# Query projection inside the state space phase, column groups in its tail, chunked normalisations

## The chip, the core and the metric

One program runs on one core of a Trainium2 chip: TensorE (matmuls, in traces PE, its weight loads PEld), VectorE (DVE), ScalarE (ACT), GpSimd (POOL) and SyncE (SP), whose queue issues nearly all DMAs. The metric is the device time of one execution in microseconds, as the median of several runs.

## What is computed

The reference is a two-layer perceiver block over 512 tokens of width 512 and 8192 context rows of width 384, all in float32. Cut to its skeleton:

```python
def reference(x, ctx, ...):                                  # x 512 x 512, ctx 8192 x 384
    x = x + cross_attention(layernorm(x), ctx)               # 16 heads of 64: q = ln(x) @ w_q, k, v from ctx
    x = x + kl_attention(layernorm(x))
    x = x + ternary_ffn(layernorm(x))
    x = x + film_block(layernorm(x), ctx)                    # top-k attention, S4D convolution, then:
    #   xt = x_text + y
    #   h  = gelu(layernorm(xt, g_ffn, b_ffn) @ W1 + b1) @ W2 + b2
    #   return layernorm(xt + h, g_norm_out, b_norm_out)
    x = x + causal_attention(layernorm(x))                   # begins with a second layernorm: ln_w, ln_b
    x = x + experts(layernorm(x))
    return x
```

The S4D convolution needs the spectrum of a kernel K that depends on weights only: K[d, l] = 2 Re sum_n dC[d, n] exp(dtA[d, n] l). The program factors exp(a l) for l = 32 i + c into a "right" factor (32 values of c) and a "left" factor (16 values of i), so that K for one channel d is a 64-state product of 128 x 32 by 128 x 16 (real and imaginary parts stacked on the partitions).

## The kernel before

The program is a chain of phases (class Phase, L61). Each opens its buffers and semaphores and ends in a barrier over all engines, so work of one phase doesn't run under another. Inside a phase every engine has its own instruction list, written out by hand, in order; engines meet only at semaphores (wait_ge, then_inc). Chain (L29) makes VectorE wait for its own last result. The order of phases is: state space spectrum, split, cross attention heads, output, KL attention, ternary feed-forward, top-k attention, film and convolution, feed-forward, causal attention, experts.

**State space spectrum** (state_space_spectrum, L1046). VectorE and ScalarE turn the parameters into `both`, TensorE transposes it (L1364), VectorE copies it to `par`. Then a loop of 16 rounds (two halves h of 256 channels, eight rounds each) makes the factors: VectorE computes angles (L1291 to L1295), ScalarE their sines (L1175), VectorE multiplies (L1299 to L1319). Woven into the rounds is work for the context: ScalarE and VectorE split blocks of 512 context rows into a bf16 high and low part (L1182, L1323), SP loads and stores them, TensorE projects the keys of the top-k attention (L1375), ScalarE copies them out, GpSimd's queue stores them. When the factors of a half are ready, TensorE runs the K stage: 64 channels per group, four groups per half, one 128x32 by 16 matmul for each channel (two instructions each, as they are f32), all written to partitions 0 to 31 of PSUM (L1399):

```python
for d in range(DG):
    e = q * DG + d
    ins = pe.matmul(ps[0:SR, 2 * u + d // 32, (d % 32) * SL:(d % 32 + 1) * SL],
                    right[h][:, :, e], left[h][:, :, e], start=True, stop=True)
```

ScalarE copies each group to K with four copies (take_k, L1190), two groups of banks alternate, and a Fourier matmul (L1415) makes the spectrum, which is copied out (L1202, L1329) and stored to DRAM (kspec, L1146). The first half's K stage lies inside the rounds; the second half's comes after all rounds.

**Split** (cross_queries, L255, phase name "split"). Normalises X, transposes it, projects the queries of the 16 heads in eight blocks (L289: four f32 matmuls of 128x512, two instructions each), copies them to qT, and splits the weights w_k and w_v of the cross attention into bf16 high and low parts (L297, L298, L312, L313). The heads phase (cross_heads, L319) reads all of these.

**Feed-forward** (cross_ffn, L2001). SP first loads five rows broadcast to all partitions, then b1, w1 and w2 (4 MB each). VectorE normalises all four token tiles, multiplies by g_ffn and adds b_ffn over the whole of Y; TensorE transposes; VectorE copies the result in one piece; then 64 matmuls with w1 (L2042) and 64 with w2 (L2049). After the last output tile VectorE takes statistics, normalises, scales, shifts and adds to X, for all four tiles in each instruction or group.

**Causal attention** (causal_attention, L2097). The same shape at its start: rows and weights are loaded, X is normalised, the result is normalised a second time (L2275, L2276), scaled by ln_w and shifted by ln_b, transposed, copied, and projected (L2170). Its tri and identb casts stand between.

## Time and profile before

| | us |
|---|---|
| median of 3 runs (lowest, highest) | 3747.19 (3744.49, 3750.26) |
| profiled execution, device time | 3747.58 |
| its span | 3745.8 |
| TensorE busy | 3198.0 (85%) |
| VectorE busy | 2407.5 (64%) |
| ScalarE busy | 1822.2 (49%) |
| mean granted TensorE clock | 0.905 |

Durations below come from the one profiled execution. A view by groups gives busy time and the mean length of one instruction; matmuls overlap, so busy time over count is the pace, and the mean length is longer than it. A view in order of time gives start and length of each instruction or merged run of them, and in brackets how long its engine had been idle and who ended that.

### The profile page before, as it was taken

Reading aid. Unit: us, or ns where it says so; the run is one execution under the profiler, and the core shown is the slowest. Engines: PE = TensorE matmul, PEld = TensorE weight load, DVE = VectorE, ACT = ScalarE, POOL = GpSimd, SP = SyncE. Lnnn points to the kernel's source line nnn. Section 1 sums busy time; section 2 is a strip of 40 time slices with the busy share of each in tenths; the row PEclk is TensorE's granted clock in tenths of the full one; section 3 lists DMA queues with packets and bytes.
Section 4 is the critical chain, followed back from the end, with each engine's and each line's share of the span. In section 5 each row is a group of like instructions: output and inputs, shape, how many; then the busy total and the mean of one; then the engine's idle time right before and its main releaser. Section 6 shows DMA issues by size and latency. Waiting matters only on the chain. (4 is left out here: it accounts for less than half of the span.)

```text
span 3745.8 us, 67889 instructions
## 1 busy us (share of the span) xinstructions
PE 3198.0 (85%) x24194; PEld 1790.5 (48%) x24194; DVE 2407.5 (64%) x3743; ACT 1822.2 (49%) x2454; POOL 279.9 (7%) x171
## 2 busy tenths in 40 slices
PE   3778999999999999999984688778788869889998
PEld 1563565656565656565652333333343434444433
DVE  7935878787978787888865677877634133521222
ACT  5514767676768676767642356656500102401111
POOL 1200000000000000000000023523500000000000
PEclk7668999999999999999997787777799979989999
DMA  4533313040404041312230143333450220068998
GB/s 137 177 112 112 96 46 117 26 136 7 155 0 145 17 128 34 110 53 92 71 115 14 48 133 110 122 130 119 133 213 10 94 105 0 4 246 314 402 402 328
DMA packets 148242, 451.01 MB, mean 120 GB/s; under 512 B 16940, under 2 KB 37933, under 8 KB 146677
## 3 DMA queue, kind: packets, MB, share of 16 engines
q1 hardware_dynamic: 145908, 444.53, 33.9%
q0 software_dynamic: 2176, 4.33, 0.4%
q8 instruction: 105, 1.72, 0.2%
q14 instruction: 53, 0.43, 0.0%
HBM read 408.83 MB, written 20.05 MB: 114 GB/s over the span
## 5 line engine op out<-in xcount | busy, mean ns | idle before, releaser
L706 DVE TENSOR_TENSOR xh_prob_low<-xh_prob 128x1024 bf16<-128x1024 f32 x512 | 625.6, 1225 | 178.3 <-ACT xh_prob L600 178.3
L600 ACT ACTIVATE xh_prob<-xh_ps 128x1024 f32<-128x1024 f32 x512 | 522.9, 1024 | 272.8 <-PE xh_ps L506 260.9
L503 PE MATMUL xh_ps<-xh_v_parts,xh_prob 128*128 (+1 forms) x4096 | 422.0, 220 | 0.3 <-DVE xh_prob_low L706 0.3
L506 PE MATMUL xh_ps<-xh_v_parts,xh_prob_low 128*128 (+1 forms) x4096 | 409.0, 192 | 0.0
L491 PE MATMUL xh_ps<-xh_q_high,xh_k_parts 128*128 128x512 bf16 x1024 | 389.2, 380 | 14.4 <-ACT xh_q_low_max L593 10.2
L503 PEld LDWEIGHTS xh_ps<-xh_v_parts,xh_prob 128*128 128x128 bf16 x4096 | 367.9, 97 | 57.9 <-DVE xh_prob_low L706 0.4
L506 PEld LDWEIGHTS xh_ps<-xh_v_parts,xh_prob_low 128*128 128x128 bf16 x4096 | 362.1, 98 | 57.5
L493 PE MATMUL xh_ps<-xh_q_low_max,xh_k_high_one 128*128 128x512 bf16 x1024 | 389.0, 380 | 0.0
L575 ACT CAST xh_prob<-xh_ps 128x1024 bf16<-128x1024 f32 x384 | 375.7, 1014 | 27.1 <-PE xh_ps L482 22.2
L445 PE MATMUL xh_ps<-xh_ctx,xw_wk 128*128 128x512 bf16 x1152 | 277.3, 387 | 38.3 <-DVE xh_k_parts L652 27.4
L460 PEld LDWEIGHTS xh_ps<-xw_wv,xh_ctx 128*128 128x128 bf16 x4608 | 266.6, 100 | 54.2 <-issue 54.2
L460 PE MATMUL xh_ps<-xw_wv,xh_ctx 128*128 128x128 bf16 x4608 | 287.2, 223 | 0.0
L674 DVE TENSOR_TENSOR xh_prob<-xh_prob 128x1024 bf16<-128x1024 bf16 x360 | 246.2, 688 | 26.5 <-ACT xh_prob L575 15.6
L1586 PE MATMUL tk_ps<-tk_keys,tk_qs 33*128 33x512 f32 x512 | 180.9, 818 | 85.8 <-ACT tk_scores L1640 75.8
L1723 POOL TENSOR_TENSOR tk_acc<-tk_acc,tk_kept 128x1024 f32<-128x1024 f32 x96 | 225.8, 2360 | 354.2 <-DVE tk_kept L1795 354.2
L1610 PE MATMUL tk_ps<-tk_ctx,tk_accT 128*128 128x384 f32 x640 | 250.5, 545 | 0.0
L1735 DVE MAX8 tk_cand<-tk_scores 128x8 f32<-128x256 f32 x512 | 178.6, 412 | 41.2 <-ACT tk_scores L1640 41.2
L445 PEld LDWEIGHTS xh_ps<-xh_ctx,xw_wk 128*128 128x128 bf16 x1152 | 105.1, 98 | 204.0 <-issue 88.9
L482 PE MATMUL xh_ps<-xh_k_parts,xh_q_high 64*128 64x512 bf16 x1024 | 158.9, 389 | 41.1 <-DVE xh_tmax L665 31.1
L1610 PEld LDWEIGHTS tk_ps<-tk_ctx,tk_accT 128*128 128x128 f32 x640 | 129.9, 211 | 126.7 <-issue 68.0
L1664 ACT ACTIVATE tk_ps<-tk_scores,tk_small 128x512 f32<-128x512 f32 x256 | 166.6, 683 | 45.5 <-DVE tk_kept L1795 32.4
L652 DVE TENSOR_TENSOR xh_k_parts<-xh_ps,xh_k_parts 64x512 bf16<-64x512 f32 x256 | 176.3, 689 | 15.7 <-ACT xh_k_parts L562 10.2
(456 smaller groups left out, 4307.2 us busy)
## 6 DMA issues: line engine op xcount, KB each, us to landing
xh_ctx<-ctx_parts SPq DMA_DIRECT2D x132, 768.0 KB, 4.3
tk_ctx<-ctxN SPq DMA_DIRECT2D x80, 768.0 KB, 4.3
moe_wg<-E_rg SPq DMA_DIRECT2D x24, 2048.0 KB, 22.6
moe_wu<-E_ru SPq DMA_DIRECT2D x24, 2048.0 KB, 19.0
moe_wd<-E_rd SPq DMA_DIRECT2D x24, 2048.0 KB, 21.7
tk_keys<-topk_keys SPq DMA_DIRECT2D x132, 132.0 KB
xh_k_high_one<-xh_k_parts SPq DMA_DIRECT2D x256, 64.0 KB, 2.0
ssm_context<-ctxT SPq DMA_DIRECT2D x16, 768.0 KB, 5.7
```

What stands on the lines that cost most here:

```text
L445: ins = pe.matmul(ps[:, 0, :], wk[:, w, c, pr * P:(pr + 1) * P], ctxb[u][:, a, c, :], start=(c == 0 and a + w == 0), stop=(c == VC - 1 and ...
L460: ins = pe.matmul(ps[:, v_bank(b), g * P:(g + 1) * P], ctxb[b % NCB][:, a, c, g * P:(g + 1) * P], wv[:, w, c, pr * P:(pr + 1) * P], start= ...
L491: pe.matmul(ps[:, 2 + 2 * (u % 2) + h, :], k1[h][:, bass.ds(gt * P, P)], q1[h][:, :], start=True, stop=False)
L493: ins = pe.matmul(ps[:, 2 + 2 * (u % 2) + h, :], k2[h][:, bass.ds(gt * P, P)], q2[h][:, :], start=False, stop=True)
L503: pe.matmul(ps[:, b, at:at + 2 * XE + 1], phigh[u][:, h, t * P:(t + 1) * P], vv[:, gt, h, 0:2 * XE + 1], start=(first and at == 0), stop=F ...
L506: ins = pe.matmul(ps[:, b, at + XE:at + 2 * XE + 1], plow[u][:, h, t * P:(t + 1) * P], vv[:, gt, h, XE:2 * XE + 1], start=False, stop=last ...
L575: act.copy((rcopy if b else runner)[g - 1], ps[:, bank:bank + 2, :]).then_inc(rough_copied, 1)
L600: act.activation(prob[u][:, :, :], ps[:, 2 + 2 * (u % 2):4 + 2 * (u % 2), :], ACT.Exp, scale=XSCALE).then_inc(p_ready, 1)
L674: dve.tensor_tensor(runner[g - 1], runner[g - 1], rcopy[g - 1], ALU.max).then_inc(copy_used, 1)
L706: dve.tensor_tensor(plow[u][:, :, :], prob[u][:, :, :], phigh[u], ALU.subtract).then_inc(p_low, 1)
L1610: ins = pe.matmul(ps[:, ca_bank, 0:DV], accT[:, 4 * k + i, :], cn[k % 4][:, i, :], start=(k == 0 and i == 0), stop=(k == PT - 1 and i == 3))
L1723: pool.tensor_tensor(acc[:, g * GW:(g + 1) * GW], acc[:, g * GW:(g + 1) * GW], kept[g % 2][:, :], ALU.add).then_inc(added, 1)
```

## The change

- The phase "split" is gone. Its normalisation of X is now the first VectorE work of the state space phase; TensorE transposes chunk by chunk, ScalarE copies the chunks, and three query blocks are made ahead of the transposes of `both`, one behind them, and four after the first two key blocks. ScalarE copies all eight out: three before the rounds, one in round 0, four in round 2. As the buffers that hold them are those of the left factors, SP stores the queries to DRAM and reads them back into qT when the first half of K is done. Buffers are shared: wq lies where left magnitudes are later, Y and YT in the unused half of a right factor, the f32 weights w_k in a right factor that is done with, and w_v in the angles.
- The weights w_k and w_v are loaded late (after half of K, and after the last factor) and split by ScalarE and VectorE between the last K copy and the last spectrum copies.
- In the second half of the K stage channel d writes to partitions 32 (d mod 4) and up, so that four column groups of the array alternate. The copy out is split: ScalarE takes two of the four groups, VectorE two, in eight quarter-size copies each.
- Feed-forward: scale and shift are applied while the transposed chunks are copied, per partition, so that Y isn't passed over twice; w1 is loaded in four quarters, the first ahead of all else; b_out is added to X early; the last normalisation runs tile by tile as output tiles come.
- Causal attention: the second normalisation is folded into the first's scale (on 128x4 values), scale and shift go into the chunked copies, w_q is loaded first, and the casts come after.

```diff
+    def fold(self, dve, link, turn=1):
+
+        dve.wait_ge(self.std_ready, turn)
+        link(dve.reciprocal(self.rstd[:, :], self.std[:, :]))
+        link(dve.tensor_tensor(self.again[:, :], self.rstd[:, :], self.rstd[:, :], ALU.mult))
+        link(dve.tensor_tensor(self.again[:, :], self.again[:, :], self.mv[:, :, 1], ALU.mult))
+        dve.tensor_scalar(self.std[:, :], self.again[:, :], EPS, None, ALU.add).then_inc(self.var_ready, 1)
+
+    def normalise_folded(self, dve, link, src, dst, turn):
+        dve.wait_ge(self.std_ready, turn)
+        link(dve.reciprocal(self.again[:, :], self.std[:, :]))
+        link(dve.tensor_tensor(self.rstd[:, :], self.rstd[:, :], self.again[:, :], ALU.mult))
+        for t in range(NT):
+            ins = dve.tensor_scalar(dst[:, t, :], src[:, t, :], self.mv[:, t, 0:1], self.rstd[:, t:t + 1],
+                                    ALU.subtract, ALU.mult)
+        return ins
+
+
+def transpose_chunks(pe, ps, src, ident, turned):
+
+    for c in range(DC):
+        for t in range(NT):
+            ins = pe.transpose(ps[:, c, t * P:(t + 1) * P], src[:, t, c * P:(c + 1) * P], ident[:, :])
+        ins.then_inc(turned, 1)
...
-            cross_queries(nc, io, X, ident, wk, wv, qT)
+            room = pw.sb("weights", [P, 2, VC * XH * XE])
+            wk, wv = [room[:, k, :].bitcast(BF16).rearrange("p (w c n) -> p w c n", w=2, c=VC) for k in range(2)]
+            state_space_spectrum(nc, io, kspec, ident, ctx_hl, topk_keys, X, qT, q_dram, room, wk, wv)
...
+        wq = flat[:, 0:DC * XH * XE].rearrange("p (c n) -> p c n", c=DC)
+        Y = right[1][:, SR // 2:3 * SR // 4, :].rearrange("p c d -> p (c d)").rearrange("p (t d) -> p t d", t=NT)
+        YT = right[1][:, 3 * SR // 4:SR, :].rearrange("p c d -> p (c d)").rearrange("p (t d) -> p t d", t=DC)
+        w32 = [right[0][:, SR // 2:SR // 2 + 12, :].rearrange("p c d -> p (c d)"),
+               turns[:, :, :, :].rearrange("p u c d -> p (u c d)")[:, 0:VC * XH * XE]]
+        staged = left[1][:, :, :].rearrange("p c d -> p (c d)").rearrange("p (n t) -> p n t", n=PAIRS)
...
+            sp.dma_start(wq, io["L0_w_q"].rearrange("(c p) n -> p c n", p=P)).then_inc(wq_loaded, 16)
...
+            for u in range(2):
+                store_parts(u, u)
+                sp.wait_ge(keys_done, u + 1)
+                load_context(2 + u, u)
+            sp.wait_ge(q_out, PAIRS)
+            sp.dma_start(q_dram, staged).then_inc(q_stored, 16)
+            with sp.Fori(1, NGB // 2 - 1) as g:
                 for u in range(2):
                     store_parts(2 * g + u, u)
                     sp.wait_ge(keys_done, 2 * g + u + 1)
                     load_context(2 * g + 2 + u, u)
+            sp.wait_ge(k_done, HD // DG)
+            sp.dma_start(w32[0].rearrange("p (c n) -> p c n", c=VC),
+                         io["L0_w_k"].rearrange("(c p) n -> p c n", p=P)).then_inc(w_loaded[0], 16)
+            sp.wait_ge(q_stored, 16)
+            sp.dma_start(qT[:, :, :], q_dram).then_inc(q_back, 16)
+            store_parts(NGB - 2, 0)
+            sp.wait_ge(factors, 4)
+            sp.dma_start(w32[1].rearrange("p (c n) -> p c n", c=VC),
+                         io["L0_w_v"].rearrange("(c p) n -> p c n", p=P)).then_inc(w_loaded[1], 16)
+            store_parts(NGB - 1, 1)
             for u in range(2):
-                store_parts(NGB - 2 + u, u)
                 sp.wait_ge(parts_stored[u], 16 * (NGB // 2))
+            sp.wait_ge(q_back, 16)
...
+                act.wait_ge(y_turned, c + 1)
+                act.copy(YT[:, c, :], ps[:, c, :]).then_inc(yT_ready, 1)
...
+            def take_k_half(g):
+
+                act.wait_ge(k_done, g + 1)
+                for e in range(2):
+                    for c in range(4):
+                        ins = act.copy(K[SR * c:SR * (c + 1), :, g * DG:(g + 1) * DG].rearrange("p i (b q e) -> p e i b q", b=2, e=4)[:, e, :, :, :],
+                                       ps[SR * e:SR * (e + 1), 2 * (g % 2):2 * (g % 2) + 2, :].rearrange("p b (q e i c) -> p e c i b q", e=4, i=4, c=4)[:, e, c, :, :, :])
+                ins.then_inc(k_out, 1)
...
+            for n in range(3):
+                take_queries(n)
             act.wait_ge(par_ready, 1)
             right_magnitudes(0, range(SR))
             for m in range(2 * ROUNDS):
                 sines(m)
+                if m == 0:
+                    take_queries(3)
+                if m == 2:
+                    for n in range(4, PAIRS):
+                        take_queries(n)
...
-                take_k(g)
+                take_k_half(g)
+            act.wait_ge(factors, 4)
+            for k, part in enumerate((x_wk, x_wv)):
+                act.wait_ge(w_loaded[k], 16)
+                act.copy(part[:, 0, :, :], w32[k].rearrange("p (c n) -> p c n", c=VC)).then_inc(w_high, 1)
...
+            ln.normalise(dve, link, X, Y).then_inc(y_ready, 1)
...
+                    if h:
+                        dve.wait_ge(q_stored, 16)
...
+            for g in range(4, NDG):
+
+                dve.wait_ge(k_done, g + 1)
+                for e in range(2, 4):
+                    for c in range(4):
+                        ins = dve.tensor_copy(K[SR * c:SR * (c + 1), :, g * DG:(g + 1) * DG].rearrange("p i (b q e) -> p e i b q", b=2, e=4)[:, e, :, :, :],
+                                              ps[SR * e:SR * (e + 1), 2 * (g % 2):2 * (g % 2) + 2, :].rearrange("p b (q e i c) -> p e c i b q", e=4, i=4, c=4)[:, e, c, :, :, :])
+                ins.then_inc(k_out_high, 1)
+            for k, part in enumerate((x_wk, x_wv)):
+                dve.wait_ge(w_loaded[k], 16)
+                dve.wait_ge(w_high, k + 1)
+                dve.tensor_tensor(part[:, 1, :, :], w32[k].rearrange("p (c n) -> p c n", c=VC), part[:, 0, :, :], ALU.subtract)
...
+            pe.wait_ge(y_ready, 1)
+            transpose_chunks(pe, ps, Y, ident, y_turned)
+
+            def queries(n):
+                for c in range(DC):
+                    ins = pe.matmul(ps[:, q_bank(n), :], wq[:, c, n * P:(n + 1) * P], YT[:, c, :],
+                                    start=(c == 0), stop=(c == DC - 1))
+                ins.then_inc(q_done, 1)
+
+            pe.wait_ge(yT_ready, DC)
+            pe.wait_ge(wq_loaded, 16)
+            for n in range(3):
+                queries(n)
...
+            queries(3)
...
+            for b in range(2):
                 project_keys(b)
+            pe.wait_ge(par_ready, 2)
+            for n in range(4, PAIRS):
+                queries(n)
+            for b in range(2, 9):
+                project_keys(b)
+            pe.wait_ge(q_out, PAIRS)
...
+                    if g >= 6:
+                        pe.wait_ge(k_out_high, g - 5)
...
-                        ins = pe.matmul(ps[0:SR, 2 * u + d // 32, (d % 32) * SL:(d % 32 + 1) * SL],
-                                        right[h][:, :, e], left[h][:, :, e], start=True, stop=True)
+                        rows = slice(SR * (d % 4), SR * (d % 4 + 1)) if h else slice(0, SR)
+                        ins = pe.matmul(ps[rows, 2 * u + d // 32, (d % 32) * SL:(d % 32 + 1) * SL],
+                                        right[h][:, :, e], left[h][:, :, e], start=True, stop=True, skip_group_check=True)
...
+            load_w1(0)
+            for n, r in cols.items():
+                sp.dma_start(r[:, :], io["F1_" + n]).then_inc(col_loaded, 16)
+            sp.dma_start(b1[:, :], io["F1_b1"]).then_inc(col_loaded, 16)
+            for q in range(1, 4):
+                load_w1(q)
...
+                    if n == 0:
+                        pe.wait_ge(yT_ready, c + 1)
...
+                act.wait_ge(ln.var_ready, t + 2)
+                act.activation(ln.std[:, t:t + 1], ln.std[:, t:t + 1], ACT.Sqrt).then_inc(ln.std_ready, 1)
...
-            link(dve.tensor_tensor(Y[:, :, :], Y[:, :, :], over_tokens(rows["g_ffn"]), ALU.mult))
-            dve.tensor_tensor(Y[:, :, :], Y[:, :, :], over_tokens(rows["b_ffn"]), ALU.add).then_inc(y_ready, 1)
-            dve.wait_ge(turned, 1)
-            dve.tensor_copy(YT[:, :, :], ps[:, 0:4, :]).then_inc(yT_ready, 1)
+            ln.normalise(dve, link, xt, Y, 1).then_inc(y_ready, 1)
+            dve.wait_ge(col_loaded, 16 * 3)
+            for c in range(DC):
+                dve.wait_ge(turned, c + 1)
+                dve.tensor_scalar(YT[:, c, :], ps[:, c, :], cols["g_ffn"][:, c:c + 1], cols["b_ffn"][:, c:c + 1],
+                                  ALU.mult, ALU.add).then_inc(yT_ready, 1)
+            dve.wait_ge(row_loaded, 16 * 3)
+            dve.tensor_tensor(X[:, :, :], X[:, :, :], over_tokens(rows["b_out"]), ALU.add)
...
-            ln.stats(dve, link, xt)
-            link(ln.normalise(dve, link, xt, Y, 2))
-            link(dve.tensor_tensor(Y[:, :, :], Y[:, :, :], over_tokens(rows["g_out"]), ALU.mult))
-            link(dve.tensor_tensor(Y[:, :, :], Y[:, :, :], over_tokens(rows["b_out"]), ALU.add))
-            dve.tensor_tensor(X[:, :, :], X[:, :, :], Y[:, :, :], ALU.add)
+                link(dve.bn_stats(ln.bn[:, t, :], xt[:, t, :]))
+                link(dve.bn_aggr(ln.mv[:, t, :], ln.bn[:, t, :]))
+                dve.tensor_scalar(ln.std[:, t:t + 1], ln.mv[:, t, 1:2], EPS, None, ALU.add).then_inc(ln.var_ready, 1)
+                dve.wait_ge(ln.std_ready, t + 2)
+                link(dve.reciprocal(ln.rstd[:, t:t + 1], ln.std[:, t:t + 1]))
+                link(dve.tensor_scalar(Y[:, t, :], xt[:, t, :], ln.mv[:, t, 0:1], ln.rstd[:, t:t + 1],
+                                       ALU.subtract, ALU.mult))
+                link(dve.tensor_tensor(Y[:, t, :], Y[:, t, :], rows["g_out"][:, :], ALU.mult))
+                dve.tensor_tensor(X[:, t, :], X[:, t, :], Y[:, t, :], ALU.add)
...
+            load_w(0)
+            for n, r in lnc.items():
+                sp.dma_start(r[:, :], io["A1_" + n]).then_inc(col_loaded, 16)
+            sp.dma_start(bqk[:, :, :], io["A1_b_qk"]).then_inc(row_loaded, 16)
+            load_w(1)
...
-            link(ln.normalise(dve, link, X, Y, 1))
-            ln.stats(dve, link, Y)
-            link(ln.normalise(dve, link, Y, Y, 2))
-            dve.wait_ge(row_loaded, 16 * 6)
+            ln.fold(dve, link, 1)
+            ln.normalise_folded(dve, link, X, Y, 2).then_inc(y_ready, 1)
+            dve.wait_ge(col_loaded, 16 * 2)
+            for c in range(DC):
+                dve.wait_ge(turned, c + 1)
+                dve.tensor_scalar(YT[:, c, :], ps[:, c, :], lnc["ln_w"][:, c:c + 1], lnc["ln_b"][:, c:c + 1],
+                                  ALU.mult, ALU.add).then_inc(yT_ready, 1)
+            dve.wait_ge(row_loaded, 16 * 4)
             dve.tensor_copy(tri[:, :], tri32[:, :])
-            dve.tensor_copy(identb[:, :], ident[:, :])
-            link(dve.tensor_tensor(Y[:, :, :], Y[:, :, :], over_tokens(rows["ln_w"]), ALU.mult))
-            dve.tensor_tensor(Y[:, :, :], Y[:, :, :], over_tokens(rows["ln_b"]), ALU.add).then_inc(y_ready, 1)
-            dve.wait_ge(turned, 1)
-            dve.tensor_copy(YT[:, :, :], ps[:, 0:4, :]).then_inc(yT_ready, 1)
+            dve.tensor_copy(identb[:, :], ident[:, :]).then_inc(tri_ready, 1)
```

## Rows read from the trace of the kernel before

**Rows 1.** Stretch by engine, state space loop: stretch, length, busy (count), clock, DMA

```profile
36.00:211.00 175.00, 114.92 (x688) 71.88 (x687) 172.99 (x204) 109.50 (x171) 39.77 (x68) 0.69 0.48 163
```

**Rows 2.** Groups by line, 206 to 262 us: busy, mean ns, idle before

```profile
L1399 PE MATMUL ssm_ps<-ssm_left,ssm_right 128*32 128x16 f32 x512 | 33.7, 225 | 7.5 <-DVE ssm_left L1319 7.5
...
L1415 PE MATMUL ssm_ps<-ssm_both,ssm_early 128*128 128x256 f32 x64 | 15.9, 414 | 1.6 <-ACT ssm_both L1195 1.6
...
L1195 ACT COPY ssm_both<-ssm_ps 32x256 f32<-32x256 f32 x16 | 5.8, 365 | 35.3 <-PE ssm_ps L1399 35.2
```

**Rows 3.** Order in time, split phase and start of the next: start, length

```profile
269.08 0.40 SPq L277 DMA_DIRECT2D split_wq<-L_w_q  x1
...
274.66 3.67 PE L128 MATMUL split_ps<-ident,split_y 128*128 128x128 f32 x16 [13.60 <-DVE split_y L119]
...
280.72 30.53 PE L289 MATMUL split_ps<-split_yT,split_wq 128*128 128x512 f32 x64 [2.38 <-DVE split_yT L309]
...
284.58 2.75 ACT L297 CAST xw_wk<-split_w 128x3072 bf16<-128x3072 f32 x1 [12.13 <-DMA split_w<-L_w_v]
...
290.01 3.36 DVE L312 TENSOR_TENSOR xw_wk<-split_w,xw_wk 128x3072 bf16<-128x3072 f32 x1 [9.35 <-ACT xw_wv L298]
...
312.56 2.11 SPq L404 DMA_DIRECT2D xh_ctx<-ctx_parts  x4
```

**Rows 4.** Order in time, start of the state space phase

```profile
6.61 1.28 ACT L1153 ACT_TABLE_LOAD   x1 [6.61 <-PEq L2701]
...
12.00 0.26 DVE L1237 TENSOR_SCALAR ssm_early<-ssm_early,ssm_dt 128x64 f32<-128x64 f32 x1 [12.00 <-ACT ssm_dt L1153]
...
16.83 0.42 ACT L1155 ACTIVATE ssm_early<-ssm_early 128x256 f32<-128x256 f32 x1 [4.95 <-DVEq L1250]
...
31.61 3.67 PE L1364 MATMUL ssm_ps<-ident,ssm_both 128*128 128x128 f32 x16 [31.61 <-DVE ssm_both L1278]
```

**Rows 5.** TensorE inside the K stage: stretch, length, busy (count), granted clock, DMA

```profile
153.20:156.20 3.00, 3.00 (x47) 1.00 0.88 316
157.20:160.20 3.00, 3.00 (x49) 0.50 0.00 1
```

**Rows 6.** Groups by line and shape, TensorE, whole span

```profile
L2505 PE MATMUL moe_ps<-moe_wu,moe_xeT 128*64 128x512 f32 x384 | 87.7, 598 | 0.0
...
L2452 PE MATMUL moe_ps<-moe_yT,moe_wu 128*128 128x512 f32 x64 | 28.8, 592 | 0.0
...
L2497 PE MATMUL moe_ps<-moe_sel,moe_xs_parts 128*128 128x64 bf16 x800 | 27.7, 193 | 0.0
...
L2212 PE MATMUL ca_ps<-ca_probT,ca_v 128*64 128x128 f32 x32 | 3.1, 273 | 0.0
```

**Rows 7.** Order in time, feed-forward up to its matmuls

```profile
2900.81 1.92 DVE L119 TENSOR_SCALAR ffn_y<-fb_xt,ffn_mv,ffn_rstd 128x512 f32<-128x512 f32 x4
2906.06 2.29 DVE L2068 TENSOR_TENSOR ffn_y<-ffn_y,ffn_g_ffn 128x2048 f32<-128x2048 f32 x1 [3.33 <-DMA ffn_b<-F_b]
...
2916.79 0.70 PE L2042 MATMUL ffn_ps<-ffn_yT,ffn_w 128*128 128x512 f32 x1 [2.38 <-DVE ffn_yT L2071]
```

**Rows 8.** Order in time, end of the feed-forward

```profile
3029.77 0.69 DVE L2075 TENSOR_TENSOR fb_xt<-ffn_ps,fb_xt 128x512 f32<-128x512 f32 x1 [13.04 <-PE ffn_ps L2049]
...
3040.67 2.29 DVE L2080 TENSOR_TENSOR X<-X,ffn_y 128x2048 f32<-128x2048 f32 x1
```

**Rows 9.** Order in time, causal attention up to its matmuls

```profile
3047.30 1.92 DVE L119 TENSOR_SCALAR ca_y<-X,ca_mv,ca_rstd 128x512 f32<-128x512 f32 x4
...
3052.83 1.91 DVE L119 TENSOR_SCALAR ca_y<-ca_y,ca_mv,ca_rstd 128x512 f32<-128x512 f32 x4
...
3065.78 1.22 PE L2170 MATMUL ca_ps<-ca_yT,ca_w_q 128*128 128x512 f32 x1 [2.38 <-DVE ca_yT L2283]
```

**Rows 10.** DMA issues: KB each, median us to landing

```profile
split_wq<-L_w_q SPq DMA_DIRECT2D x1, 2048.0 KB, 7.7
...
X<-x SPq DMA_DIRECT2D x1, 1024.0 KB, 5.2
```

162 lines of the change are left out of this document (70 added, 92 removed).

## Prediction

> **What bounds the kernel now.** The program is a chain of phases, each closed by a barrier, so a microsecond taken off the last engine of one phase comes off the whole. I read the phases the change touches one by one: the busy time by stretch first, then the order in time at the phase borders, then the groups by line for durations.
>
> In the state space phase VectorE is the bound from 36 to 211 us: busy 173.0 of 175.0 us, with ScalarE at 109.5 and TensorE at 114.9 [rows 1]. Then it is done, and TensorE alone sets the end: 512 small matmuls (the second half of K, L1399) in 33.7 us, a copy out of 1.5 us (four of 0.36), a spectrum of 15.9 us [rows 2]. The next phase, "split", runs from 269.08 to 312.56: 43.5 us in which TensorE waits 5.5 us for a normalisation, turns Y in 3.67, waits for a copy, and makes eight query blocks in 30.5 [rows 3]. The feed-forward (L2001) and the causal attention (L2097) begin and end with a serial run on VectorE while TensorE idles [rows 7 to 9].
>
> **The split phase goes.** Everything in 269.08 to 312.56 leaves its place: minus 43.5 us [rows 3]. The barrier and the store of kspec ahead of it stay. What is moved has to find cover:
>
> - *Normalisation at the start.* It takes 5.5 us on VectorE (from 269.1 to the first turn at 274.66 [rows 3]). The phase's own VectorE work begins at 12.00, waiting for loads [rows 4], while X is there when the phase opens at 6.61 [rows 4]; so it ends at 12.15. Cost 0.15 us; 1.3 if a table load of ScalarE between root and exponential falls behind the wait for the loads. ScalarE's four copies of YT follow the turns (12.2 to 15.9) and end near 16.5; the exponential queued behind them ran at 16.83 [rows 4]. Nothing, with 0.3 to spare.
> - *Three query blocks before the transposes.* The weight is now the seventh load on the SP queue; six issues of some 0.5 us from 6.61 put its own near 9.7 (an issue takes 0.40 [rows 3]), and the same load took 7.7 us [rows 10], so it lands at 17.4. Three of eight blocks are 3/8 of 30.5 = 11.4 us, ending at 28.8, before the transposes that VectorE waits for at 31.6 [rows 4]. If all 24 of their matmuls ran at the low clock, twice 0.43 us each, they would end near 38 and cost 6. Beyond zero on the other side: a warm array can turn `both` faster than 3.67 us, at best in half of it. I take a gain of 1.0, range +1.8 to minus 6.
> - *The other five blocks and eight copies.* TensorE has 60 us idle up to 211 and gets 5 x 3.4 = 17; ScalarE has 65 idle and gets 8 copies of about 0.6 = 4.7, at rounds 0 and 2, where the sine of the next round waits for VectorE anyway [rows 1]. I take 0; if a sine came late by a whole burst of four copies it is 2.4.
> - *SP queue.* Its new waits (queries out; half of K done; q stored; the fourth factor) stand ahead of stores of context parts and loads of context. Storing q and reading it back are 2 MB each and the weights 3 MB: about 27 us of transfer inside 175 in which the DMA engines are busy 0.48 [rows 1]. The load of w_v waits for the last factor, then the last store of parts: both land during the K stage. VectorE's wait for q stored comes ten rounds later. I take 0, bound 3.
> - *Weight parts in the tail.* After the last K copy ScalarE needs 2 x 2.75 and VectorE ends its two subtractions of 3.36 [rows 3] some 9.5 us after the start of the spectrum, which lasts 15.9 [rows 2]; the spectrum's copies wait in their queues and still end before the last. The cover is the spectrum: 6 us of slack, none lost.
>
> **The column groups.** L1399 puts 128x32 weights and 16 moving columns through one column group: 33.7 / 512 = 66 ns per matmul [rows 2]. The pace is the same at granted clock 1.00 (47 records in 3 us) and 0.50 (49) [rows 5], so streaming in the array isn't what takes it; what remains is the turn of load, switch, matmul in the one group, or the issue of instructions, or the read of weights that lie 1 KB apart. In the experts' phase two groups of 64 alternate, and 128x512 matmuls pass at 87.7 / 384 = 228 ns, against 28.8 / 64 = 450 at full width; the small alternating ones of L2212 take 3.1 / 32 = 97 ns [rows 6]. So groups do run beside each other, their weight loads included. How fast pairs can be issued: the gather at L2497 passes load and matmul in 27.7 / 800 = 34.6 ns [rows 6]. Bounds for the new stage: 66 ns (gain 0) and 66/4 = 16.5 ns (8.4 us, gain 25.3). I take 34.6, the row nearest to it in size of matmul: 512 x 34.6 = 17.7 us, gain 16.0. The copy out is split in two halves of eight quarter-size copies; one of full size takes 0.36 [rows 2], a quarter of it no less than half of that, say 0.2; eight are 1.6 us against 1.5, cost 0.1, and below the 4.4 us that a group of 128 then takes, so it isn't the new bound.
>
> The Trainium skill speaks against this: "TensorE: Matmul & The Clock Gate", section "Back-to-back issue gap", has the sequencer spend about 62 ns per matmul when its hardware decoder is off, and 66 ns looks like that. By it, an estimate, the stage would keep 512 x 62 = 31.7 us and gain 2. The row of 34.6 ns disagrees with it. "TensorEngine Tiling (Array Packing)", section "Theoretical Speedup", allows up to 4x for 32 columns; no row of this kernel shows four groups.
>
> **Feed-forward, front.** Now: normalised at 2902.73, then 3.3 us of waiting for parameter rows, two passes of 2.29, turns 3.68, one copy of 2.29, and matmuls from 2916.79 [rows 7]. After: the turns start at 2902.8, go on to 2906.5, and the copies (with scale and shift in them) run chunk by chunk beside them. The first matmul needs chunk 0 and a quarter of w1, 1 MB at the head of the queue; X, 1 MB in like rows, took 5.2 us [rows 10], so it is in by 2902.4, and the small columns a microsecond later. Matmuls from 2906.6: gain 10.2. The two additions moved behind it (b_out, b2) lie under 55 us of matmuls.
>
> **Feed-forward, end.** From the last addition's end at 3030.46 to 3042.96: 12.5 us for four tiles at once [rows 8]. After, three tiles are done under the matmuls, and the last is left. From statistics to reciprocal four tiles take 3.58 (3049.25 to 3052.83 [rows 9]); one takes between a quarter of it and all, and as the statistics are most of it I take 1.5. Normalising it is 1.91 / 4 = 0.48 to 0.54, and two passes of 0.69 each [rows 8] follow: 3.7 with the gaps. Gain 8.8 (6.7 if the 3.58 stayed whole).
>
> **Causal attention, front.** The second normalisation becomes arithmetic on 128x4: its 5.5 us (3049.25 to 3054.74) become seven steps of about 0.2, 1.4 us; casts and two passes of 2.29 leave, the copy is chunked [rows 9]. First pass ended at 3049.22; less its 1.92, plus 1.4 and 1.92, Y is ready at 3050.6; turns to 3054.3, matmuls at once, against 3065.78. The weight w_q is now first and in by 3051.4 [rows 10]. Gain 11.4.
>
> In the last two, turns and matmuls now follow without a gap, so the array may warm earlier or later than before; plus or minus 1.5 each, taken as 0.
>
> **Sum.** 43.5 - 0.15 + 1.0 + 16.0 - 0.1 + 10.2 + 8.8 + 11.4 = 90.65. The profiled execution took 3747.58 (span 3745.8), 0.4 above the median of the runs: 3656.9.
>
> **Rivals.**
> - *Column groups give nothing*, the 66 ns being issue or the strided read. For: same pace at both clocks. Against: the 34.6 ns row, though that one is bf16 with weights side by side. Time 3656.9 + 16 = 3672.9. Chance 0.25; a part of it (45 to 60 ns, about 3666) 0.12.
> - *Four groups run fully*: 16.5 ns, another 9 us off, 3648. Chance 0.06.
> - *The front is late*: the query blocks run cold or their weight lands late, TensorE still multiplies at 31.6, and all of VectorE's 175 us shift. Up to 7 us, 3664. For: this array starts cold; against: the 2.8 us of slack. Chance 0.1.
> - *Slower than before*: each change of column group drains the array. Then a matmul costs its whole 225 ns [rows 2] and the stage 115.2 us, 81.5 more, against 74.65 gained elsewhere: 3754. It decides from (33.7 + 74.65) / 512 = 212 ns on. Against: the alternating rows show 97 and 228 ns. Chance 0.01. On this the same tiling page, section "Key Properties", says that changing the mode drains but not changing the tile, and the trace agrees.
>
> **How the numbers follow.** Likeliest 0.46, 3650 to 3662. The range takes in both ends of the column groups with the bounds of the front and the warm-up: 3648 to 3677. About 0.2% (7.5 us) is what a measurement here can tell from no change. All cases but the last are faster by over 1.9%; a further 0.01 stays for what I don't see: faster 0.98, same 0.01, slower 0.01.
>
> **What would show it.** L1399 in the second half: 512 in about 17.7 us (pace). First DVE of the phase's own near 12.2, the transposes of `both` not later than 31.8, VectorE still about 173 busy of 175. kspec stored, and the next phase starting without another normalisation. The feed-forward's first matmul 9.4 us after its statistics begin, causal's 10.6 after. It would be wrong by more than the range if a wait on SP stalled the context loads, or if the K stage grew.

## The result and the profile after

The kernel after takes 3645.48 us (median of 3 runs, 3645.14 to 3651.99) against 3747.19 before: 101.7 us less, ratio 0.9734 with a 95% interval of 0.972 to 0.9748. The forecast was 3656.9 with 3648.0 as its low end, so the direction was right and the saving was larger than the range allowed: at 3645.48 the median lies 2.5 us below it. That margin is smaller than the kernel's own spread, some 6 us: five more runs of the same kernel have their median at 3648.7 (after_again, below), just inside the range. So it was partly chance on which side of the low end the median fell; that the forecast's centre was 8 to 11 us too high was not. The same untouched stretches also differ from one profiled execution to the next: the heads take 1498.7 to 1503.4 us (two runs apart, which come below), the top-k part 602.4 to 606.3. I therefore compare stages, not totals.

The profiled execution took 3651.99, span 3650.2, against 3745.8 before. First the busy time by stretch of the kernel after, for the stretch of [rows 1] and the one behind it (columns: stretch, length, busy PE, PEld, DVE, ACT, POOL with counts, granted clock, DMA share, GB/s):

```profile
36.00:211.00 175.00, 124.94 (x794) 74.39 (x794) 172.99 (x203) 109.70 (x173) 38.83 (x68) 0.76 0.57 198
211.00:247.00 36.00, 29.01 (x499) 26.16 (x496) 27.21 (x39) 20.06 (x35) 0.00 (x0) 0.66 0.15 58
```

VectorE is as full as before, 172.99 of 175, and its last factor is ready at 208.2 us instead of 209.9: what was moved in there cost nothing. The start of the phase in order of time (start, length), which answers to [rows 4]:

```profile
12.03 0.25 DVE L1273 TENSOR_SCALAR ssm_early<-ssm_early,ssm_dt 128x64 f32<-128x64 f32 x1
12.16 3.67 PE L146 MATMUL ssm_ps<-ident,ssm_right 128*128 128x128 f32 x16 [12.16 <-DVE ssm_right L120]
...
16.85 0.42 ACT L1163 ACTIVATE ssm_early<-ssm_early 128x256 f32<-128x256 f32 x1 [0.39 <-DVEq L1286]
...
18.02 13.40 PE L1416 MATMUL ssm_ps<-ssm_right,xw_weights 128*128 128x512 f32 x24 [2.18 <-DMA xw_weights<-L_w_q]
```

Then the groups by line from 206 to 255 us, beside [rows 2] (L1474 is the old L1399, L1217 and L1386 the two halves of the copy out):

```profile
L1492 PE MATMUL ssm_ps<-ssm_both,ssm_early 128*128 128x256 f32 x64 | 16.3, 423 | 3.2 <-issue 3.2
L1474 PE MATMUL ssm_ps<-ssm_left,ssm_right 128*32 128x16 f32 x512 | 15.6, 266 | 13.9 <-DVE ssm_left L1357 10.2 <-DVE ssm_both L1386 2.5 <-issue 1.2
...
L1386 DVE COPY ssm_both<-ssm_ps 32x64 f32<-32x64 f32 x32 | 14.2, 443 | 0.5
L1217 ACT COPY ssm_both<-ssm_ps 32x64 f32<-32x64 f32 x32 | 14.1, 440 | 9.0 <-PE ssm_ps L1474 8.6
```

And the same place in order of time:

```profile
208.11 6.73 DVE L1361 TENSOR_TENSOR ssm_context_parts<-ssm_context,ssm_context_parts 128x1536 bf16<-128x1536 f32 x1
...
208.25 6.74 PE L1474 MATMUL ssm_ps<-ssm_left,ssm_right 128*32 128x16 f32 x212 [10.15 <-DVE ssm_left L1357]
...
216.06 14.64 DVE L1386 COPY ssm_both<-ssm_ps 32x64 f32<-32x64 f32 x32
...
219.17 3.55 PE L1474 MATMUL ssm_ps<-ssm_left,ssm_right 128*32 128x16 f32 x128 [1.62 <-DVE ssm_both L1386]
...
223.64 3.94 PE L1474 MATMUL ssm_ps<-ssm_left,ssm_right 128*32 128x16 f32 x128 [0.92 <-DVE ssm_both L1386]
...
230.80 1.62 PE L1492 MATMUL ssm_ps<-ssm_both,ssm_early 128*128 128x256 f32 x3 [3.22 <-issue]
```

TensorE needs 28 to 31 ns for one of the small matmuls (3.55 and 3.94 us for 128), less than I forecast. But the spectrum starts only at 230.80, 22.55 us after the first of them, because VectorE is late: a context part of 6.73 us (its mean over the loop is 1.76), two spectrum copies, and 32 copies at one every 0.46 us (most take 0.27 to 0.28, the longest 1.28), without a break from 208.11 to 230.70. TensorE waits for these copies (1.62, 0.92 us), and the spectrum starts 0.1 us after the last of them.

The starts of the two later phases, beside [rows 7] and [rows 9]:

```profile
2844.98 1.92 DVE L120 TENSOR_SCALAR ffn_y<-fb_xt,ffn_mv,ffn_rstd 128x512 f32<-128x512 f32 x4
...
2850.23 8.32 PE L2132 MATMUL ffn_ps<-ffn_yT,ffn_w 128*128 128x512 f32 x19
...
2961.34 0.69 DVE L2170 TENSOR_TENSOR fb_xt<-ffn_ps,fb_xt 128x512 f32<-128x512 f32 x1 [9.44 <-PE ffn_ps L2139]
...
2964.95 0.69 DVE L2179 TENSOR_TENSOR X<-X,ffn_y 128x512 f32<-128x512 f32 x1
...
2971.26 1.92 DVE L137 TENSOR_SCALAR ca_y<-X,ca_mv,ca_rstd 128x512 f32<-128x512 f32 x4
...
2976.51 13.90 PE L2279 MATMUL ca_ps<-ca_yT,ca_w_q 128*128 128x512 f32 x32
```

By the starts of the stages in both traces, the 95.6 us between the two spans lie so: the heads' phase starts at 255.3 instead of 312.6 (57.3); the feed-forward is 20.2 shorter (12.6 up to its second weight, 7.6 from there to the causal normalisation); the causal attention is 19.9 shorter (16.3 up to its first row maximum, 3.6 behind it); the rest of the program, whose code is untouched, is 1.8 longer in sum.

### The profile page after: what moved, and what is told of

Its sections match the earlier page's. It is cut to its first block and busy times, and to the rows that moved or that the text cites. A ratio compares the mean times of both kernels' runs of the same rounds, so it can differ in the third digit from the quotient of the medians.

```text
span 3650.2 us, 67655 instructions
## 1 busy us (share of the span) xinstructions
PE 3126.7 (86%) x23918; PEld 1762.9 (48%) x24194; DVE 2413.2 (66%) x3775; ACT 1832.4 (50%) x2481; POOL 278.9 (8%) x171
## 5 line engine op out<-in xcount | busy, mean ns | idle before, releaser
L453 PE MATMUL xh_ps<-xh_q_high,xh_k_parts 128*128 128x512 bf16 x896 | 340.7, 380 | 4.1 <-ACT xh_prob L562 4.1
L407 PE MATMUL xh_ps<-xh_ctx,xw_weights 128*128 128x512 bf16 x1033 | 251.0, 387 | 69.4 <-DVE xh_k_parts L614 49.5
L422 PEld LDWEIGHTS xh_ps<-xw_weights,xh_ctx 128*128 128x128 bf16 x4608 | 266.4, 100 | 54.2 <-issue 54.2
L422 PE MATMUL xh_ps<-xw_weights,xh_ctx 128*128 128x128 bf16 x4608 | 286.9, 223 | 0.0
L407 PEld LDWEIGHTS xh_ps<-xh_ctx,xw_weights 128*128 128x128 bf16 x1152 | 105.0, 98 | 210.0 <-issue 87.1
L614 DVE TENSOR_TENSOR xh_k_parts<-xh_ps,xh_k_parts 64x512 bf16<-64x512 f32 x256 | 176.4, 689 | 15.7 <-ACT xh_k_parts L524 10.2
```

The lines of the kernel that those rows point to most:

```text
L407: ins = pe.matmul(ps[:, 0, :], wk[:, w, c, pr * P:(pr + 1) * P], ctxb[u][:, a, c, :], start=(c == 0 and a + w == 0), stop=(c == VC - 1 and ...
L422: ins = pe.matmul(ps[:, v_bank(b), g * P:(g + 1) * P], ctxb[b % NCB][:, a, c, g * P:(g + 1) * P], wv[:, w, c, pr * P:(pr + 1) * P], start= ...
L453: pe.matmul(ps[:, 2 + 2 * (u % 2) + h, :], k1[h][:, bass.ds(gt * P, P)], q1[h][:, :], start=True, stop=False)
```

## The experiments

Each was timed beside the kernel before on the same chip (median there 3745.13, 3749.8, 3750.07 and 3749.51, on three chips), and its ratio is to that. "Heads start" is the first instruction of the attention heads' phase: it holds all that the first part of the change does.

**The same kernel once more.**

> The changed kernel, unedited, in more rounds and with a second profile. Theory A (the profiled execution of the first set was at the slow end, since a few microseconds depend on when the TensorE clock is granted): median 3645 to 3648, and the second profile about 3645, with the 6 us less spread over the phases that this change doesn't touch, or in the stretches where the granted clock differs. Theory B (the gain in causal attention was itself luck of the clock): the profile shows the attention stage, 3060.7 to 3148.0 in the first, back at about 91 us in place of 87.3 and the first projection at 30.6 in place of 27.6.

3648.7 us, ratio 0.9741 (0.9727 to 0.9754), heads start 254.3, attention stage again 87.3 us. The stage's speed isn't an accident of one run: theory B is out.

**Column groups: one, and two.** one_group takes away the row offset and VectorE's half of the copy; two_groups alternates two.

```diff
-                        rows = slice(SR * (d % 4), SR * (d % 4 + 1)) if h else slice(0, SR)
+                        rows = slice(0, SR)
...
-                take_k_half(g)
+                take_k(g)
```

> Undoes the column groups alone: all channels of the second half write to partitions 0 to 31, ScalarE copies out as before. From the traces, K stage 35.2 us again in place of 22.5: 12.7 us slower than the changed kernel, about 3658. VectorE's last context part, which took 6.73 us beside the four groups and 1.75 beside one, back at 1.75 if the four groups cause its stretch; if the load of w_v that now lands beside it causes it, it stays near 6.

> Two column groups instead of four, four copies of 128 elements per engine and group. If each group's chain of load, switch and matmul takes 66 ns whatever the others do: 33 ns per matmul, 17 us for 512. If the contention (copies of 1.3 to 1.7 us beside four groups, 0.27 with TensorE idle) comes with the rate of strided reads, it is about half: context part 3 to 4 us, K stage 19 to 21 us in place of 22.5, 1 to 3 us faster than the changed kernel. If contention is all or nothing: same time as the changed kernel or slower.

two_groups: 3649.45 (ratio 0.9745, 0.9732 to 0.9759), heads start 257.9, the stage's matmuls at 45 ns (23.2 us for 512): what two groups lose on TensorE, 7.6 us, shows at the heads start as only 2.6 to 3.6, as VectorE then isn't the bound. Neither the 33 ns per matmul nor the 1 to 3 us of gain that the expectation named came. one_group: 3707.6 (0.99, 0.9885 to 0.9915). Its matmuls take 33.7 us again and the heads start 13.7 us late, but the total is 59 us worse. The heads, which no edit touches, took 1543.4 us in place of 1502.5. VectorE's waits in the heads' phase (line, what for: us in total, times, longest), first of one_group:

```profile
DVE xh_prob_low L668 <- ACT xh_prob L562: 153.3, 427, 1.8
DVE xh_tmax L627 <- PE xh_ps L444: 42.1, 29, 5.1
DVE xh_tmax L627 <- issue: 32.7, 6, 5.8
```

then of after_again:

```profile
DVE xh_prob_low L668 <- ACT xh_prob L562: 155.0, 429, 1.9
DVE xh_tmax L627 <- PE xh_ps L444: 34.6, 29, 4.5
```

Six times VectorE stood for up to 5.8 us ahead of the first maxima of a head, released by nothing that the trace shows. There are two queues for instructions. One, q8, moved as much in both (70 and 71 packets). The other is q14, for one_group and then after_again in the same stretch (packets, MB, share):

```profile
q14 instruction: 38, 0.31, 0.1%
```

```profile
q14 instruction: 7, 0.06, 0.0%
```

That suggests instruction fetches, which the shorter VectorE program (32 copies less) has moved. So the length was restored:

```diff
+            for g in range(4, NDG):
+                dve.wait_ge(k_done, g + 1)
+                for e in range(8):
+                    dve.memset(pad[:, 8 * (g - 4) + e:8 * (g - 4) + e + 1], 0.0)
```

> The kernel after with its kernel matrix products in one column group, as in one_group, and VectorE's 32 removed copies replaced by 32 memsets of one column of a tile that nothing reads, at the same place of its program. Theory: the 41 us that one_group lost in the attention heads (1543.4 against 1502.5 us from that phase's start to its last row maxima, in code that the edit does not touch) are instruction fetches of VectorE's loop, which the shorter program has moved in memory: in one_group VectorE stood idle six times for 32.7 us in all ahead of the first running maximum of a head, for no releaser, and the instruction queue moved 38 packets there against 7. With the length restored: heads 1502 to 1504 us, 7 or 8 packets, no such idle time, and 3661 to 3664 us in all, 13 to 14 us over the kernel after. Rival: the loss comes from the one column group itself (its timing, or the order in which the queues then stand); then the heads stay at 1543 us and the time at 3706 to 3708 us.

3661.23 us (0.9764, 0.9749 to 0.9779), heads 1503.4, 7 packets, no such wait. Adding 32 instructions that do nothing gives 46 us back, 40 of them in the heads. So the length of VectorE's program makes the loss, and the rival is out. That the six waits are fetches is read from the packets; no run shows where the program lay in memory. This also gives the column groups' true worth: 12.5 us by the medians (3661.23 against 3648.7), 8.6 by the two ratios (they come from different chips), 13.3 to 14.3 by the heads start (268.6 against 255.3 and 254.3), which leaves out the rest of the program; not the 59 of one_group.

**What the four groups crowd.** The context part beside the stage took 1.75 us with one group, 2.41 with two, 6.73 and 6.99 with four, though it reads and writes only SBUF. The load of w_v, the rival in one_group's expectation, runs beside it each time, so it isn't the cause. In side_by_side_4 the operands are columns that lie together (a column's numbers lie 256 numbers, 1 KB, apart in the kernel after; the 64 in my expectation is a slip). Other numbers are multiplied then, so only the times of this stage count:

```diff
+                        if h:
+                            rw = right[1][:, :, :].rearrange("p c d -> p (c d)")[:, e * SR:(e + 1) * SR]
+                            lf = left[1][:, :, :].rearrange("p c d -> p (c d)")[:, e * SL:(e + 1) * SL]
```

> The kernel after, but for the second half of the kernel matrix the weight and moving operands are read as columns that lie side by side, not 64 columns of f32 apart; the numbers that are multiplied are others, so that part of the computation is changed. In the kernel after the 512 matmuls of that half take some 28 to 31 ns each while VectorE's context part takes 6.7 to 7.0 us (1.75 beside one group, 2.4 beside two) and single copies up to 1.3 us in place of 0.27. Theory A (the spread reads of four groups at once crowd SBUF, which VectorE needs too): context part back to 1.8 to 2.5 us, copies 0.27 to 0.4 us throughout, the half 3 to 6 us shorter, the heads start at 249 to 252 us in place of 254 to 255. Theory B (it is the rate of matmuls and their writes to PSUM, however their operands lie): context part 6 to 7 us, heads start within 1 us of 254.3 to 255.3. Theory C (the matmuls are held back by the spread reads too): the groups' pace falls below 25 ns as well.

Groups by line from 205 to 250 us:

```profile
L1386 DVE COPY ssm_both<-ssm_ps 32x64 f32<-32x64 f32 x32 | 8.7, 271 | 6.9 <-PE ssm_ps L1478 6.4
L1217 ACT COPY ssm_both<-ssm_ps 32x64 f32<-32x64 f32 x32 | 8.4, 262 | 11.1 <-PE ssm_ps L1478 10.8
L1478 PE MATMUL ssm_ps<-ssm_left,ssm_right 128*32 128x16 f32 x512 | 7.7, 215 | 18.5 <-DVE ssm_left L1357 10.2 <-issue 8.3
```

and in order of time:

```profile
208.06 1.75 DVE L1361 TENSOR_TENSOR ssm_context_parts<-ssm_context,ssm_context_parts 128x1536 bf16<-128x1536 f32 x1
...
208.20 3.07 PE L1478 MATMUL ssm_ps<-ssm_left,ssm_right 128*32 128x16 f32 x212 [10.15 <-DVE ssm_left L1357]
...
215.63 1.90 PE L1478 MATMUL ssm_ps<-ssm_left,ssm_right 128*32 128x16 f32 x127 [4.37 <-issue]
...
219.51 1.91 PE L1478 MATMUL ssm_ps<-ssm_left,ssm_right 128*32 128x16 f32 x128 [1.97 <-issue]
...
223.39 0.83 PE L1478 MATMUL ssm_ps<-ssm_left,ssm_right 128*32 128x16 f32 x45 [1.98 <-issue]
```

A and C hold together. The matmuls pass at 1.91 / 128 = 15 ns, the context part is back at 1.75, copies at 0.27 and 0.26, heads start 250.8. The context part lies, but for its first 0.1 us, beside unbroken matmuls (208.20 to 211.27) and isn't disturbed at half the time per matmul, so it is the spread reads and not the rate of matmuls or their writes. The copies say less, as TensorE rests during most of them.

The 15 ns don't hold over the stage, though. TensorE stops three times in the middle of a group, for 4.37, 1.97 and 1.98 us, released by nothing that the trace shows, and from the first pause on once for every further 128 matmuls. From the first to the last the 512 take 16.0 us, 31 ns each. With its weight load each matmul is two instructions, and between 205 and 230 us there are four packets on q8; that instructions come too late would fit, but no run tests it. In the kernel after the first of these pauses is there too (1.22 us ahead of 216.21); the later ones don't show, as TensorE waits for VectorE in between. (The total of 3604.11 isn't to be compared: the experts' phase took 425.8 us in place of 469 with these other numbers.) With one column group (again other numbers):

> one_group with the second half's operands read as numbers that lie side by side (other numbers are multiplied, so that part of the computation is changed; VectorE's program is as short as in one_group, so the heads phase takes 41 us more again). In one_group a matmul takes 66 ns. Theory A (the 66 ns are the reading of spread columns, mostly the 32 columns of weights): 30 to 45 ns a matmul, the half 10 us or more shorter. Theory B (one column group's load, fill and drain in turn make the 66 ns, however the operands lie, and spread reads only crowd when four groups overlap): 60 to 66 ns, the heads start within 1.5 us of 268.

27.5 us for 512, 54 ns, heads start 261.2 instead of 268.0. VectorE's program is as short as one_group's, and the heads' phase is slow again, with the same six waits (32.7 us in all) and 38 packets on q14. The 54 ns lie between the two theories, nearer to B: of the 66 ns some 12 are the spread read, and 54 are what one group takes in turn. With side-by-side operands four groups are 54 / 15 = 3.6 times one; with spread ones 66 / 28 to 66 / 31, 2.1 to 2.4 times; each of these is a pace without the pauses.

The Trainium skill, "SBUF — State Buffer", section "Who interferes with whom", says that only the ports that VectorE and GpSimd share cause contention, and that TensorE and ScalarE never wait for anyone. The runs disagree: a VectorE instruction on SBUF took 3.8 to 4.0 times its time beside four groups, and ScalarE's eight copies 3.66 to 3.78 us instead of 2.18. The same page of the Trainium skill (section "Door 1: The DMA port swizzle") has an f32 access that leaves its 16-byte line pay a penalty; that agrees with 28 to 31 against 15 ns.

**Reordering VectorE.** In late_part the last context part comes behind the 32 copies.

> The kernel after with VectorE's last context part moved behind its 32 copies of the kernel matrix. Theory (VectorE's chain of context part, spectrum copies and 32 copies ends the second half of the kernel matrix: 22.55 us from its first matmul to the spectrum): with the part out of the chain the first copy can start at about 213 us instead of 216, the chain ends 3 to 4 us sooner, the heads start at 251 to 252 us, and 3643 to 3646 us in all. Rival (the copies then run beside TensorE's groups for longer, each up to 1.3 us instead of 0.27): the gain is given back, heads at 254 to 255 us, within 1 us of the kernel after.

Heads start 252.7, 1.6 to 2.6 us sooner, but 3648.11 (0.9728, 0.9715 to 0.9741) can't be told from the 3648.7 of the kernel after. What came to stand beside the groups became slow in its turn: the two spectrum copies took 5.40 us instead of 1.27, and the 32 copies stayed slow (mean 419 ns). So the theory's shorter chain gave about half of what it promised, and the rival took the rest.

**A layout that is side by side for real.** columns_together lays the second half's factors transposed, so that producers write spread and TensorE reads together; columns_late adds late_part's order.

```diff
+        right_1 = right[1][:, :, :].rearrange("p c d -> p (c d)").rearrange("p (d c) -> p c d", c=SR)
+        left_1 = left[1][:, :, :].rearrange("p c d -> p (c d)").rearrange("p (d c) -> p c d", c=SL)
```

> The kernel after with the second half's factors laid so that the 32 and the 16 numbers of one column lie side by side (the same numbers and the same products as in the kernel after). ScalarE's exponentials and VectorE's products then write spread by 128 and 64 bytes; 16 exponentials run later. Theory A (spread reads by TensorE crowd SBUF; spread writes by one engine at a time do not): groups of 128 matmuls in 1.9 to 2.2 us instead of 3.6 to 3.9, context part 1.75 instead of 6.7 to 7.0 us, copies 0.27 us, heads start 3.5 to 4.5 us sooner (250 to 251 us), 3641 to 3645 us in all. Rival B (the spread writes cost VectorE or ScalarE as much or more): its products in the second half rise over 2.29 us each, or ScalarE's exponentials over 0.40; each 10 per cent on the twelve products of the second half is 2.7 us on VectorE's path; then 3645 to 3660 us.

> columns_together with the context part behind the copies as in late_part. Theory A: with the copies at 0.27 us the chain is 1.75 us shorter by the moved part, heads start 1 to 2 us sooner than in columns_together, 3640 to 3644 us. Rival: the chain is then TensorE's and ScalarE's (4 groups, ScalarE's 8 copies of a group 2.1 us), and nothing is gained over columns_together.

3668.42 (0.9786, 0.9772 to 0.9799) and 3670.06 (0.9795, 0.9781 to 0.9809): 20 us slower than the kernel after, more than even rival B allowed. The matmuls do run at 15 ns between the same pauses, and from the first of them to the spectrum it is 17.6 us instead of 22.55. But they start at 231.8 instead of 208.3, as VectorE is late (groups by line, 30 to 208 us, columns_together):

```profile
L1347 DVE TENSOR_TENSOR ssm_right<-ssm_right,ssm_ang 128x2048 f32<-128x2048 f32 x8 | 26.4, 3306 | 0.2 <-ACT ssm_ang L1191 0.2
L1363 DVE TENSOR_TENSOR ssm_context_parts<-ssm_context,ssm_context_parts 128x1536 bf16<-128x1536 f32 x14 | 24.6, 1757 | 7.6 <-ACT ssm_context_parts L1198 7.2
...
L1337 DVE TENSOR_TENSOR ssm_left<-ssm_ang,ssm_par 128x2048 f32<-128x2048 f32 x2 | 7.4, 3693 | 0.0
```

The first line mixes the four products of the first half, unchanged at 2.29, with four of the second at up to 4.6. The ten products of the second half together take 16.4 us more, in the stretch where VectorE is the bound: rival B. The other 7.2 us are mostly not the layout's: this edit also lets 16 of ScalarE's exponentials run later, in one burst of 32 (90.19 to 104.62), and VectorE waits 7.2 us for the context cast queued behind them. An estimate from these rows (16.4 less the 5.0 won in the stage) has the layout losing 11 us even without that wait; no run shows it alone. columns_late's heads start at 272.5, 1.9 us before columns_together's 274.4, as its theory A had it, and its total can't be told from the other.

**The two later parts alone, and together.** Each is the kernel before with one or both of them.

> The kernel before with the feed forward's part of the change alone. Theory A (the two terms stand by themselves: 12.6 us between the first normalised block and the second weight, 7.6 us at the end, less what the next phase's start gives back): 19 to 21 us faster than before, ratio 0.9944 to 0.9950. Theory B (some of it is given back in the causal attention, which would start from an idle TensorE): 15 to 17 us, ratio 0.9955 to 0.9960.

> The kernel before with the causal attention's part of the change alone (folded, chunked normalisation). Theory A (the gain is the shorter start, and a TensorE that comes to the projections and to the attention warm, independent of what ran earlier): the projections start 12 us sooner, their first weight takes 3 us less at the full clock, the attention 3.6 us less; 18 to 20 us faster than before, ratio 0.9947 to 0.9953. Theory B (the warm attention stage hangs on how the earlier parts left the clock, or is luck of the run): 14 to 16 us, ratio 0.9958 to 0.9963. The prediction's term was 11.4 us (0.9970).

> The same kernel as causal_only. If the stage's time belongs to the kernel: attention stage 94 us again, with the fall of the clock in the same place. If it belongs to the run: any of 87 to 94 us. In all 15 to 19 us faster than before.

> The kernel before with the feed forward's and the causal attention's parts of the change, the state space phase and its split phase as before. Theory A (what TensorE did just ahead of the attention sets where its clock falls: the feed forward's end and the causal front together): attention stage 87.3 us with no fall of the clock, as in the kernel after; the two parts give 20.5 and 19.9 us, 40 us in all, ratio 0.9885 to 0.9900. Theory B (the stage's time hangs on the run or on what lies far ahead): a stage of 88 to 94 us and 33 to 39 us in all, ratio 0.9896 to 0.9912.

> The kernel after with the feed forward as before. Theory A (as above): TensorE comes to the causal part as in causal_only, so the attention stage takes 94.1 us with the clock at two thirds on its entry, and the whole is 20.2 + 6.8 = 27 us slower than the kernel after, 3672 to 3677 us. Theory B (the stage hangs on the run, or on the state space phase): 87.3 us there, 20 us slower, 3665 to 3670 us.

ffn_only: 3725.89, ratio 0.9944 (0.993 to 0.9957). causal_only: 3732.52, 0.9957 (0.9943 to 0.997); again 3735.92, 0.9968 (0.9957 to 0.9979). Both parts: 3709.69, 0.9899 (0.9882 to 0.9915). no_ffn_part, the kernel after without the feed-forward's part: 3677.26, 0.98 (0.9782 to 0.9819). By the medians the feed-forward's part is worth 23.9 us, the causal one 17.3 and 13.6, both 39.8: they add up within the spread of the runs. By the trace of ffn_only the feed-forward is 20.5 us shorter (126.0 against 146.5), and the causal front and the attention stage are as before (105.7 and 90.9): its theory A. By the traces the causal front gives its 16 us in each of them (89.8 to 90.0 us up to the first maximum, against 105.7), whatever ran ahead of it. The attention stage (first row maximum to output projection) is where they differ. TensorE in the 91 us from that maximum, in order before, after, causal_gap (below), causal_only, causal_only_again, no_ffn_part, ffn_and_causal (stretch, length, busy, granted clock, DMA share, GB/s; 1.00 is the higher of the clock's two levels, 0.50 the lower):

```profile
3153.00:3244.00 91.00, 74.61 (x475) 0.94 0.00 1
```

```profile
3061.00:3152.00 91.00, 74.47 (x482) 1.00 0.00 1
```

```profile
3063.00:3154.00 91.00, 74.61 (x480) 0.98 0.00 1
```

```profile
3133.00:3224.00 91.00, 76.30 (x464) 0.90 0.00 1
```

```profile
3136.00:3227.00 91.00, 74.82 (x474) 0.94 0.00 1
```

```profile
3084.00:3175.00 91.00, 74.74 (x474) 0.94 0.00 1
```

```profile
3112.00:3203.00 91.00, 74.74 (x474) 0.94 0.00 1
```

The stage took 90.9, 87.3, 88.5, 94.1, 91.2, 91.3 and 91.3 us: its length follows the mean granted clock. It was 87.3 or 87.4 in all ten profiled executions that hold all parts of the change and this causal front (after, after_again and eight with edits to the state space phase alone); without one of the parts it was never under 90.9. So neither theory A of ffn_and_causal (the feed-forward's and the causal part suffice) nor plain luck of the run explains it, and two profiles of one kernel, causal_only, still differ by 2.9 us. What decides where the clock falls stays open.

**The gap between turns and matmuls put back.** causal_gap keeps the folded normalisation, but the copies wait for all turns and the matmuls for all copies.

```diff
-                        if k == 0 and n == 0:
-                            pe.wait_ge(yT_ready, c + 1)
+                    if k == 0 and n == 0:
+                        pe.wait_ge(yT_ready, DC)
```

> Causal attention's projections wait for all four chunks, and the copies wait for all four turns, so that TensorE has a gap between turns and matmuls again, about 3 us in place of none. Theory A (the gap is what kept the clock low for the first projection): the first projection back at 30.6 us or so from 27.6, the gap's 3 us on top, 6 us slower than the changed kernel in all, and possibly a little more later. Theory B (the clock at the start is luck or given by something else): only the gap's 3 us.

3654.01 (0.9757, 0.9743 to 0.977), 5.3 us slower than after_again; in the traces 5.1 more up to the first maximum and 1.2 behind it. The gap itself is 3.23 us, with the first projection's matmuls up to 1191 ns each where the full clock gives 592:

```profile
2977.08 4.42 PE L2279 MATMUL ca_ps<-ca_yT,ca_w_q 128*128 128x512 f32 x6 [3.23 <-DVE ca_yT L2389]
```

Theory A holds, at a smaller price than it named. Here a pause of 3.23 us cost TensorE its length and nearly 2 us of low clock behind it: the granted clock was 1.00 from the first projection on in the kernel after, and 0.50 for the first 2 us of it here.

## Why the prediction was right or wrong, step by step

- *The split phase goes, 43.5.* Right. The store of kspec to the next phase is 7.41 us, as it was (7.32).
- *Normalisation at the start, 0.15.* 0.03: VectorE's own work at 12.03 against 12.00 [rows 4]. The exponential at 16.85 as forecast, with no table load in its way.
- *Front, 1.0.* 1.7. The weight landed at 18.0 (forecast 17.4), the queries ended at 31.42, not 28.8, since three blocks took 13.4 us and not 11.4: their matmuls took up to 1193 ns, twice the later 592, until about 24 us (here the record of the granted clock says 1.00 all the same); `both` was ready at 31.6 all the same, and a warm array turned it in 1.97 instead of 3.67. The slack was 0.2 us, not 2.8.
- *Other blocks, SP queue, weight parts: 0.* Right: VectorE 172.99 busy of 175, and its last weight part ended at 239.3 beside a spectrum that ran to 247.1.
- *Column groups, 16.0, and quarter copies, -0.1.* Gained 12.7 together (22.55 us to the spectrum against 35.26), and 0.5 of it went into a spectrum of 16.3. The array's part was better than forecast (28 to 31 ns, not 34.6). The copies at "say 0.2" and "not the new bound" failed: a quarter copy takes 0.27 undisturbed, 0.44 on average beside the groups, and with the disturbed context part VectorE became the bound. I had bounded the copies by TensorE's 4.4 us a group without asking what else was in their queue, and what four groups' reads do to the others. The rival that the groups give nothing is out. By the Trainium skill's 62 ns per matmul ("TensorE: Matmul & The Clock Gate", section "Back-to-back issue gap") the stage would have kept an estimated 31.7 us; 28 to 31 and 15 ns disagree. The Trainium skill, "TensorEngine Tiling (Array Packing)", section "Theoretical Speedup", allows up to 4 times for 32 columns: 3.6 with side-by-side operands agrees.
- *Feed-forward, 10.2 and 8.8.* By their own measure right: 5.25 us from normalisation to first matmul against 15.98, 10.7; and 3.61 from the last addition to the end against 12.5, 8.9. (Among the starts of the stages this end shows as 7.6, since the folded arithmetic now lies ahead of the causal normalisation; those 1.3 us are back in the causal 16.3.)
- *Causal front, 11.4.* 12.0, from the feed-forward's end to the first matmul (10.87 against 22.82).
- *"The array may warm earlier or later; plus or minus 1.5 each, taken as 0."* This is the step that failed. The warm-up was worth 1.9 us in the feed-forward's first projection (12.6 less 10.7) and 3.1 in the causal one: 5.0, outside my bound of 3. The attention behind it gave 3.6 more, for which I had no term at all: 8.6 in sum. In the kernel before, the first matmuls of either projection took up to 1061 and 1222 ns against 592 later, and the granted clock over the attention was 0.94: rows that I had at hand and didn't turn into a sum. TensorE in the first 14 us of the feed-forward's projection, before and after:

```profile
2916.80:2930.80 14.00, 14.00 (x29) 0.88 0.63 233
```

```profile
2850.20:2864.20 14.00, 14.00 (x35) 1.00 1.05 377
```

What the closed pause itself gives is shown for the causal front: causal_only starts its projection with the clock up and takes 27.6 us for it, causal_gap puts a pause back and pays. In the feed-forward it is only about half of the 1.9: ffn_only and ffn_and_causal close the same pause, but their first matmuls with w1 still take up to 1061 ns (granted clock 0.94 over the first 14 us in ffn_only), and the stage from the first to the second weight takes 56.7 us, against 57.7 before and 55.9 after. The other 0.8 us come only where the state space part is changed too. Why, and why the attention stage behaves alike, stays open.

In sum: forecast 90.65. The first part came out 2.95 short (57.3 against 60.25), the later two 9.7 over (40.1 against 30.4), the untouched code 1.8 longer: 95.6, the difference of the two spans. The two errors partly cancel, which is luck; without the contention the miss would have been larger. These 95.6 are 4.95 us over the forecast; the other 6.5 of the 11.4 between 3656.9 and 3645.48 come from the profiled execution, 3651.99, being the slowest of its three. The range was narrower than its own terms as well: it was to hold both ends of the column groups with the bounds of the front and of the warm-up, and 3656.9 less 9.3, 0.8 and 3.0 is 3643.8, not 3648.
